# Weighting the query corners on VectorE in two halves, in place of one GpSimd multiply

**Profiler page.** How to read it: one execution, slowest core, us unless ns; L and a number is a source line. 1 busy time by engine, 2 the same in 40 slices (tenths; PEclk the granted TensorE clock), 3 DMA queues, 4 the chain that set the end, 5 groups by cost and what they waited for, 6 DMA issues and landing times.

```text
span 1687.2 us, 29228 instructions
## 1 busy us (share of the span) xinstructions
PE 1365.2 (81%) x8672; PEld 1098.0 (65%) x8672; DVE 1393.3 (83%) x4178; ACT 717.0 (42%) x1937; POOL 1142.7 (68%) x1052
## 2 busy tenths in 40 slices
PE   2344576888979798897889888897989889999897
PEld 1344475766858586775768676675768676767564
DVE  4387898989999987999799897999799999998422
ACT  0213325353544545353453635453354536463532
POOL 4777787777777777677767777677767777673000
PEclk9966789998999999999999999999999999999999
DMA  3333434333333333233333423333333423231000
GB/s 116 100 121 88 125 88 124 89 103 107 103 112 104 114 90 107 94 102 112 111 93 100 127 83 108 96 103 112 109 99 95 129 86 108 87 106 44 6 5 10
DMA packets 75346, 160.81 MB, mean 95 GB/s; under 512 B 38689, under 2 KB 40225, under 8 KB 72993
## 3 DMA queue, kind: packets, MB, share of 16 engines
q0 software_dynamic: 49152, 134.28, 27.4%
q1 hardware_dynamic: 26016, 24.39, 4.7%
HBM read 154.09 MB, written 4.51 MB: 94 GB/s over the span
## 4 chain that ended last, share of the span: by engine, by line
PE 34%; DVE 20%; issue 20%; POOL 20%; ACT 4%; DMA 2%; DVEq 1%; SPq 0%; POOLq 0%; ACTq 0%
POOL G L425 19%; PE kv L483 7%; PE ring L608 5%; DVE G L1100 4%; PE pA L451 3%; PE ring L596 2%; PE ring L587 2%; PE ring L583 2%; PE pA L538 2%; PE pB L538 2%; DVE g L1115 2%; PE ring L610 2%; DMA G<-in_fm_rows,idx 1%; DVE hats L1075 1%; PE tbank L472 1%
## 5 line engine op out<-in xcount | busy, mean ns | idle before, releaser
L425 POOL DMA_INDIRECT G<-in_fm_rows,idx x1024 | 1062.9, 1038 | 369.9 <-issue 307.0
L483 PE MATMUL kv<-wkv,sT 128*128 128x128 f32 x2048 | 302.3, 309 | 188.3 <-DVE prodv L1142 180.8
L483 PEld LDWEIGHTS kv<-wkv,sT 128*128 128x128 f32 x2048 | 281.5, 220 | 219.5 <-DVE prodv L1142 115.0
L1100 DVE TENSOR_TENSOR G<-G,w 128x512 f32<-128x512 f32 x432 | 291.6, 680 | 37.4 <-DMA G<-in_fm_rows,idx 37.4
L831 ACT ACTIVATE a<-ring,b 128x384 f32<-128x384 f32 x288 | 165.6, 579 | 192.9 <-PE ring L587 118.2
L777 ACT ACTIVATE G<-G,w 128x64 f32<-128x64 f32 x640 | 161.0, 335 | 179.5 <-DMA G<-in_fm_rows,idx 179.0
L768 ACT ACTIVATE sT<-tbank 128x512 f32<-128x512 f32 x256 | 137.1, 586 | 134.2 <-PE tbank L472 134.0
L1115 DVE TENSOR_TENSOR g<-G 128x512 f32<-128x512 f32 x256 | 173.5, 680 | 0.4 <-ACT G L777 0.4
L583 PE MATMUL ring<-X,w 128*128 128x384 f32 x288 | 126.2, 547 | 44.3 <-DVE states L1220 19.3
L472 PE MATMUL tbank<-ident,g 128*128 128x128 f32 x1024 | 139.5, 281 | 18.1 <-DVE g L1115 18.0
L472 PEld LDWEIGHTS tbank<-ident,g 128*128 128x128 f32 x1024 | 123.4, 148 | 32.8 <-DVE g L1115 19.6
(11 more groups left out here) (134 smaller groups left out, 2184.8 us busy)
## 6 DMA issues: line engine op xcount, KB each, us to landing
qc<-in_qcorn SPq DMA_DIRECT2D x16, 1024.0 KB, 5.7
G<-in_fm_rows,idx POOLq DMA_INDIRECT x1024
out<-fin SPq DMA_DIRECT2D x32, 96.0 KB
corner_w<-in_wtab SPq DMA_DIRECT2D x1, 1024.0 KB, 6.9
out<-fin SPq DMA_DIRECT2D x16, 64.0 KB
w<-in_w_in SPq DMA_DIRECT2D x2, 192.0 KB, 2.5
H<-in_txt SPq DMA_DIRECT2D x16, 19.2 KB
out<-fin SPq DMA_DIRECT2D x16, 19.2 KB
```

What stands on the lines that cost most here:

```text
L425: nc.gpsimd.indirect_dma_start(out=G[:, t, k * 4 * CH:(k + 1) * 4 * CH], out_offset=None, in_=fm_rows, in_offset=bass.IndirectOffsetOnAxis ...
L483: mm = nc.tensor.matmul(kv[:, k, :], sT[t % 2][:, k, :], wkv[:], start=True, stop=True)
L1100: V.tensor_tensor(view, view, w4[par][:, t, 4 * k:4 * (k + PIECE)].unsqueeze(2).to_broadcast([P, 4 * PIECE, CH]), ALU.mult).then_inc(g_wei ...
```

**Old kernel.**

| what | value |
|---|---|
| the profiled execution's own time | 1689.02 us |
| its span | 1687.2 us |
| TensorE matmul busy | 1365.2 us (81%) |
| VectorE busy | 1393.3 us (83%) |
| GpSimd busy | 1142.7 us (68%) |
| ScalarE busy | 717.0 us (42%) |
| gathers, GpSimd L425 | x1024, 1062.9 us, mean 1038 ns; 307.0 us between them, 62.9 us waiting for VectorE's idx |
| corner multiply, GpSimd L408 | x16, 72.5 us, mean 4534 ns |
| VectorE L942, x1 | 4475 ns |
| mean of VectorE L1029, L1067, L1070 (x16 each) | 546, 475, 570 ns |
| mean of VectorE L1280, L1310 (x16 each), L1087 (x32) | 488, 406, 424 ns |
| mean of VectorE L1026, L1048, 128x128, x16 | 284 ns |
| mean of VectorE L1023, 128x128, x16 | 285 ns |

**Reference program.**

```python
def bilinear_sample(fm, pts):
    ...
    out = v00 * (1 - wx_) * (1 - wy_) + v01 * wx_ * (1 - wy_) + v10 * (1 - wx_) * wy_ + v11 * wx_ * wy_
    return jnp.moveaxis(out, 1, -1)
...
q_feat = bilinear_sample(feature_map, ref[:, :, None, :])[:, :, 0]
queries = q_feat @ W_q.T
h = jax.nn.gelu(layer_norm(q_feat @ W_o1 + b_o1, ln_g, ln_b))
off = (h @ W_o2 + b_o2).reshape(B, Nq, NHEAD, 2) * OFFSET_SCALE
...
sampling_points = ref[:, :, None, :] + off * scale
sampled = bilinear_sample(feature_map, sampling_points)
```

**Change tried.** The GpSimd multiply of a whole batch, one batch ahead in GpSimd's order, is taken out. VectorE multiplies the corners in two halves of 512 queries each, those of two batches ahead, in the late lists of tiles 6 and 7; the corners of the first two batches are multiplied in VectorE's start. TensorE waits for each half.

```diff
-            def weight_corners(b):
-                pool.wait_ge(qc_in, 16 * (b + 1))
-                nc.gpsimd.tensor_tensor(qc[:], qc[:], corner_w[:], ALU.mult).then_inc(qc_weighted, 1)
-
             def start():
-                pool.wait_ge(sampling_consts_in, 16 * len(SAMPLING_CONSTS))
-                weight_corners(0)
+                pass
 
             def body(b, par, nxt):
-                if nxt:
-                    weight_corners(b + 1)
-
                 pool.wait_ge(idx_ready, b + 1)
...
             def queries(b, half):
 
+                pe.wait_ge(qc_weighted, 2 * b + half + 1)
                 if half == 0:
-                    pe.wait_ge(qc_weighted, b + 1)
...
+            def weight_corners(b, half):
+                at = half * (QUERIES // 2)
+                dve.wait_ge(qc_in, 16 * (b + 1))
+                V.tensor_tensor(qc[:, :, at:at + QUERIES // 2], qc[:, :, at:at + QUERIES // 2],
+                                corner_w[:, :, at:at + QUERIES // 2], ALU.mult).then_inc(qc_weighted, 1)
+                yield
+
...
+                ahead = S and not (isinstance(b, int) and b + 2 >= BATCH)
...
-                     [norm1_stats(b, par, (3, 4, 5))] * S,
+                     [norm1_stats(b, par, (3, 4, 5))] * S + [weight_corners(b + 2, 0)] * ahead,
                      [run(add_mixed(s, 1 - par, 1), norm2_stats(s, 1 - par, chunk(1)))] * M + [finish(f, par, 0)] * E),
                     ([],
                      [],
-                     [norm1_stats(b, par, (6,))] * S,
+                     [norm1_stats(b, par, (6,))] * S + [weight_corners(b + 2, 1)] * ahead,
                      [run(add_mixed(s, 1 - par, 2), norm2_stats(s, 1 - par, chunk(2)))] * M),
...
             def start():
+                drain([weight_corners(0, 0), weight_corners(0, 1)])
                 drain([offset_norm(0, 0)])
...
                 dve.wait_ge(consts_in, 16 * len(CONSTS))
+                drain([weight_corners(1, 0), weight_corners(1, 1)])
```

**Predicted.** VectorE was taken to bound the steady part. Holds of 60 us less 38 us of new multiplies gain 22 us if serial, up to 40 if partly hidden, about 10 with more TensorE waits; forecast 1665 us, range 1644 to 1684.

**After the run.** The kernel now needs 3.7% less time.

The changed kernel takes 1630.85 us (median of 4 runs, 1629.76 to 1635.71), against 1692.72 us for the kernel before in the same comparison: a ratio of 0.9632, 95% interval 0.9609 to 0.9656. It is 62 us faster; 27 us were forecast. The profiled execution takes 1630.18 us, its span is 1627.6 us.

A forecast was written before the change was run, and what follows sets the result against it.

The forecast's parts named there:

- The side: For the whole kernel: faster at 0.84, within 0.3% at 0.09, slower at 0.07.
- VectorE is held for some 60 us, and this goes away: VectorE instructions, mainly L1075 and L1276, are stretched beside GpSimd's 72.5 us of multiplies; some 60 us of excess goes.
- The GpSimd work itself is off the path: In the batch shown GpSimd waits 7.47 us for VectorE's idx after its multiply, so the 4.5 us cost nothing themselves.
- The multiplies cost VectorE 38 us, serial in the likely case: VectorE gets 32 multiplies of 1024 columns, 1.2 us each, 38 us in all; gain 22 us if all is serial.
- 2 us less at the start: At the kernel's start a 4.5 us multiply becomes 2.4 us on VectorE, 2 us less.
- The corners two batches ahead are loaded by then: When VectorE multiplies them, the corners are already loaded, since the load follows the store in the fourth tile.
- The strongest way to slower: Held time was slack waiting for TensorE, the 38 us stand on the path in the last two tiles: about 1710 us.

**Why the prediction was too small.**

The forecast was 1665 us (1644 to 1684); the kernel took 1630.85 us. The side was right, and the mechanism that was named is the main cause: VectorE was held while GpSimd multiplied. The main cause of the 62 us is that GpSimd's multiply has gone, and with it the hold: with the multiply put back on a spare tile, beside the new VectorE multiplies, the kernel took 1700.92 us, 70 us more; with VectorE delayed for about as long as the holds, and no GpSimd work added, it took 1675.82 us, 45 us more. Three terms of the sum were off, and not all one way: as time of the kernel the hold was put some 15 us too high, GpSimd's time some 20 us too low, and the new multiplies were priced some 27 to 34 us too dear. So the miss of 34 us is less than the two larger errors together.

- *VectorE is held for some 60 us, and this goes away.* Right in size: 62.7 us before in 16 stretched instructions, none after. As time of the kernel the hold is worth about 45 us when it stands alone (36 us on top of four extra gathers a batch on GpSimd): in batches 3 to 13 a delay of 4.07 us made its tile 3.1 us longer on average and the batch 2.9 us. In batches 7, 9, 11 and 13 the whole change gained more than the length of the holds, 22.2 us for 18.7. The trace offers a reason, which was not tried alone: in each of the four TensorE, waiting for the held engine, stood idle for 5.9 to 6.3 us, the granted clock was at 0.50 for some 3.5 us behind, and the 20 matmuls there took 5.5 to 6.0 us instead of 3.2.
- *The GpSimd work itself is off the path.* This step failed. It was read from one batch in the middle, where GpSimd waits 7.47 us for idx behind the multiply. In the first batches it hardly waits (5.9 us for idx between 150 and 520 us of the kernel before, against 37.0 us between 640 and 1350), and the multiply there pushed the gathers: at 306.85 us it stands alone between two of them. The time from the first gather of batch 0, 1 and 2 to that of the next batch was 89.4, 90.3 and 90.2 us before and 85.2, 87.0 and 85.6 us after: the multiply's time, 3 to 5 us each. Four extra gathers in the multiply's place, which hold nobody, cost 29.5 us (1660.36 us); by the profiled executions it is 33.1 us, of which 25.5 us up to batch 5, 0.5 us in batches 6 to 13 and 7.1 us behind. They take somewhat longer than the multiply did, so its share is more likely below that; on top of the delay of VectorE the gathers cost 20.5 us. Nothing was forecast for it.
- *The multiplies cost VectorE 38 us, serial in the likely case.* The busy time was right (38.5 us), the place in the sum wrong, and this term was mis-sized most: without any multiply of the corners the kernel took 1627.27 us, so the 38 us cost 3.6 us by the medians, 11 us by the profiled executions. The kernel with the GpSimd multiply put back beside the halves agrees: it took 8 us more than the kernel before, which has that multiply and no halves. The first half runs in a wait for TensorE ahead of the finish of tile 6 (47.5 us with the halves, 64.4 us without any, 65.7 us in the kernel before); with both halves in tile 7 the wait came back to 61.4 us and the kernel took 1644.78 us, 14 us more. The second half does lengthen tile 7. Without the halves tile 7 of batches 3 to 13 is 1.3 us shorter on average (7.70 against 8.99 us), but tiles 0 and 1 are 0.6 us longer together, so nearly half of that is given back there.
- *2 us less at the start.* The first gather by idx began at 34.83 us instead of 41.71: 7 us. Two of the stretched instructions, of 4.5 us each, stood ahead of it, and the forecast counted only the first multiply.
- *The corners two batches ahead are loaded by then.* Right: the new multiplies have 0.0 us of idle time before them.

The sum that the runs give: hold and GpSimd time together 65 us (delay and extra gathers in one kernel: 1696.33 us), or 70 us as the multiply itself, less 4 to 11 us for the new multiplies, against 62 us measured. What stays open is the split of the two in the first batches, where they overlap (25.5 and 15.7 us alone, 32.3 us together), and part of the 11.5 us that the multiply put back costs more there than the two together: 6.3 us of them are there at the first gather (43.08 against 36.78 us), behind two holds of VectorE against one delay.

The strongest way to slower, that the held time was slack while the new multiplies stand on the path, was the wrong way about: most of the held time was on the path and the new multiplies mostly in slack.

**What to carry to other kernels.**

An instruction that takes ten times the usual length of its form may be held, as it was here, and not slow: look for what runs on the other engines, and whether it ends at the same moment. When work moves from one engine to another, price it three times, each from the batches where it applies: what it took from the old engine, what it did to third parties while it ran there, and how much of it falls into waits on the new engine. One batch from the middle does not speak for the first ones; the waits of the old engine have to be read at each end of the run.

**What the runs showed of the hardware.**

A GpSimd multiply and a VectorE instruction with two inputs in SBUF waited for each other in either order: VectorE for 2.2 to 4.8 us beside 14 of the 16 multiplies of the kernel before, and GpSimd for 0.3 to 0.7 us in four of the 16 that were put back, each time until a 0.67 us instruction of VectorE ended. Beside the other two multiplies of the kernel before a tensor_scalar of 128 columns was held, for 4.2 and 5.0 us.

Behind a held VectorE instruction TensorE also lost its clock: in batches 7, 9, 11 and 13 it had been idle for 5.9 to 6.3 us, the granted clock was 0.50 over the 16 matmuls of 128 columns that followed, and they took 3.78 us each time; with an idle time of 1.4 us at the same places after the change the clock was 1.00 and they took 2.05 us.

The first batch of each later pass of the loop, two batches a pass (batches 6, 8, 10, 12), takes 95 to 99 us before and after, the second one (7, 9, 11, 13) 94 to 95 us before and 89 to 90 after. Those four first batches gained 0.6 us together (387.7 to 387.1 us) though 10.7 us of holds had gone from them, the four second ones 22.2 us. One sign of what bounds them is a wait at the head of batch 8 that the profile puts down to no other engine (timeline of VectorE, after):

```profile
782.22 0.69 DVE L1123 TENSOR_TENSOR prodk<-kv,qo 128x512 f32<-128x512 f32 x1 [2.61 <-issue]
```

What the engines wait for there wasn't tried.
